# Packed weights, dense features loaded once and transposed on chip, and full-width sums for two of four row groups in a graph network with attention

### Which function is being tuned?

```
N, F = 4096, 256                      # x [4096, 256], adj [4096, 4096] of 0 and 1, float32
# layer 0
A      = (adj != 0)
hidden = x @ W0 + b0
deg    = sum(A, axis=0)
x      = layernorm(x + A @ hidden / deg[:, None])
# layer 1: attention inside graphs; ptr cuts rows 0..2047 in 32 graphs of 64 rows,
# rows 2048..4095 belong to one further group
q, k, v = x @ Wq.T + bq, x @ Wk.T + bk, x @ Wv.T + bv
a       = where(mask, q @ k.T / 16, 0)            # mask[i, j]: same graph
scores  = (a + adj + adj) * where(mask, 1, -1e6)
x       = layernorm(x + (softmax(scores) * mask) @ v)
```

### What was edited?

- `W0` with a broadcast `b0` comes as one array `first`, the three attention weights with `bq` and `bk` as one array `second`, laid out on the host as the chip holds them; `bv` comes broadcast and early.
- `x_t` of groups 0 to 3 is loaded in the place of `xk`, that of groups 4 to 7 stays in `raw`. The separate load of the dense `x` into `xk` is gone; TensorE transposes `x_t` back (`turn_x`, 8 transposes a group, through banks 6 and 7) and ScalarE copies the result over it. The first two block loads no longer wait for the splitting of `x_t`.
- Row groups 0 and 1 are multiplied by `layer0_wide`: the high and the low half of `hid` in one product of 512 columns, into banks 0 to 3 for both row groups. ScalarE copies the high sums out (`take_high`) and VectorE adds the low ones (`add_sums`), which frees the banks; the first product of row group 1, of row group 3 and of row group 2 wait for that.
- 18 more dummy products of 256 columns run ahead of the first real one, and group 0's `hidden` starts with the products that need the high part alone, by halves.

```diff
...
     LAST_DEGREE = STREAM.index(("degree", GROUPS - 1, DG - 1))
-    X_AT = 2
+    TURN_AT = [("product", 1, DG + 1), ("product", 1, DG + 2), ("product", 1, DG + 3), ("product", 3, 0)]
+    TURNED_AT = [("degree", DG + 2, 0), ("degree", DG + 3, 0), ("product", 3, 0), ("product", 3, 1)]
...
-            words = raw_words[:, g * KT * CW:(g + 1) * KT * CW]
+            if g < DG:
+                words = xk[:, GT * g:GT * (g + 1), :].rearrange("p t f -> p (t f)")
+            else:
+                words = raw_words[:, g * KT * CW:(g + 1) * KT * CW]
             return words.rearrange("p (k w) -> p k w", k=KT)
...
-        SUMS_BANK = (0, 2, 2, 0)
+        SUMS_BANK = (0, 0, 2, 0)
         KT_BANK = ((5, 6), (7, 5), (5, 6), (2, 3))
...
         SCORE_BANK = (7, 5, 6, 7, 7, 5, 6, 7)
+        X_BANK = 6
         U_BANK, O_BANK, CONST_BANK, PT_BANK = 0, 1, 5, (6, 7, 2, 3)
...
             sp.dma_start(table_i[:, 0, :], ptr[None, :]).then_inc(ptr_loaded, 16)
-            sp.dma_start(w0f, W0.rearrange("(k p) f -> p k f", p=P)).then_inc(w0_loaded, 16)
+            sp.dma_start(first_in[:], first).then_inc(first_loaded, 16)
             for g in range(GROUPS):
                 sp.dma_start(xt_in(g), x_t[g]).then_inc(xt_loaded[g], 16)
-                if g == 0:
-                    sp.dma_start(b0b[:], b0[None, :].to_broadcast((P, F))).then_inc(b0_loaded, 16)
-            for w, dram in ((wq_in, Wq), (wk_in, Wk), (wv_in, Wv)):
-                sp.dma_start(w, dram.rearrange("(k p) f -> p k f", p=P)).then_inc(weights_loaded, 16)
-            with nc.allow_non_contiguous_dma("short columns"):
-                sp.dma_start(bq_in, bq.rearrange("(k p) -> p k", p=P)).then_inc(weights_loaded, 16)
-                sp.dma_start(bk_in, bk.rearrange("(k p) -> p k", p=P)).then_inc(weights_loaded, 16)
+            sp.dma_start(second_in[:], second).then_inc(weights_loaded, 16)
+            sp.dma_start(bvs[:], bv).then_inc(bv_loaded, 16)
...
                             sp.wait_ge(half_counted, 1)
-                    else:
+                    elif n >= QT:
...
                     slot = raw[:, n % RAW]
-                    if n == X_AT:
-                        for group in LARGE:
-                            sp.dma_start(xk[:, GT * group:GT * (group + 1), :], x[group]).then_inc(x_loaded, 16)
                     if n in INSIDE_AT:
...
             keep_busy(O_BANK, ident[:], ident[:], 12)
+            pe.wait_ge(w0_split, 1)
+            keep_busy(O_BANK, w0_hi[:, 0, 0:P], w0_hi[:, 0, :], 18)
+            def hidden_first():
+                pe.wait_ge(w0_split, 2)
+                both = [(w, k) for w in (w0_hi, w0_lo) for k in range(KT)]
+                for h in range(2):
+                    pe.wait_ge(xt_hi_ready, h + 1)
+                    for q in range(2 * h, 2 * h + 2):
+                        bank, col = hid_bank(0, q)
+                        for i, (w, k) in enumerate(both):
+                            nc.tensor.matmul(ps[:, bank, col:col + F], xT_hi[:, 0, k, q * P:(q + 1) * P], w[:, k, :],
+                                             start=(q % 2 == 0 and i == 0), stop=False, skip_group_check=True)
+                pe.wait_ge(xt_lo_ready, 1)
+                for q in range(GT):
+                    bank, col = hid_bank(0, q)
+                    for k in range(KT):
+                        last = nc.tensor.matmul(ps[:, bank, col:col + F], xT_lo[:, 0, k, q * P:(q + 1) * P], w0_hi[:, k, :],
+                                                start=False, stop=(k == KT - 1), skip_group_check=True)
+                    last.then_inc(hid_done, 1)
             def hidden(g):
-                if g == 0:
-                    pe.wait_ge(w0_split, 2)
                 pe.wait_ge(xt_lo_ready, g + 1)
...
-            for g in range(GROUPS):
+            hidden_first()
+            for g in range(1, GROUPS):
                 hidden(g)
...
-                pe.wait_ge(weights_loaded, 16 * 5)
+                pe.wait_ge(weights_loaded, 16)
                 pe.wait_ge(ones_ready, 1)
...
+            def layer0_wide(k, r, g):
+                pe.wait_ge(at_ready, k + 1)
+                if (r, g) == (1, 0):
+                    pe.wait_ge(sums_free, 2)
+                if (r, g) == (1, GROUPS - 1):
+                    steps = [(q, t) for t in range(GT) for q in range(GT)]
+                else:
+                    steps = [(q, t) for q in range(GT) for t in range(GT)]
+                for q, t in steps:
+                    first, final = g == 0 and q == 0, g == GROUPS - 1 and q == GT - 1
+                    last = nc.tensor.matmul(ps[:, t, :], at[:, k % AT, q, t * P:(t + 1) * P], hid[:, GT * g + q, :],
+                                            start=first, stop=final)
+                    if final and r == 1 and t == 1:
+                        last.then_inc(half_summed, 1)
+                last.then_inc(at_used, 1)
             def layer0_products(k, bank, g):
...
+                def turn_x(r):
+                    if r == 0:
+                        pe.wait_ge(weights_split, 1)
+                    else:
+                        pe.wait_ge(x_turned, r)
+                    for q in range(GT):
+                        for k in range(KT):
+                            last = nc.tensor.transpose(ps[:, X_BANK + q // 2, (q % 2) * F + k * P:(q % 2) * F + (k + 1) * P],
+                                                       xt_in(r)[:, k, q * P:(q + 1) * P], ident[:])
+                    last.then_inc(x_ps, 1)
                 for k, (r, g) in enumerate(ORDER):
...
-                        pe.wait_ge(sums_free, 2 if r == DG - 1 else 4)
+                        pe.wait_ge(sums_free, 3 if r == DG - 1 else 4)
+                    if ("product", r, g) in TURN_AT:
+                        turn_x(TURN_AT.index(("product", r, g)))
                     if (r, g) == (2, DG):
-                        pe.wait_ge(weights_split, 1)
+                        pe.wait_ge(x_turned, DG)
                         transpose_keys(0)
...
                         transpose_keys(2)
-                    layer0_products(k, SUMS_BANK[r], g)
+                    if r < 2:
+                        layer0_wide(k, r, g)
+                    else:
+                        layer0_products(k, SUMS_BANK[r], g)
                     if (r, g) == (0, GROUPS - 1):
...
-            xt_hi(0)
+            act.wait_ge(xt_loaded[0], 16)
+            for h in range(2):
+                half = slice(h * CW // 2, (h + 1) * CW // 2)
+                nc.scalar.copy(xT_hi[:, 0, :, half], xt_in(0)[:, :, half]).then_inc(xt_hi_ready, 1)
             xt_hi(1)
...
+                def take_high(r):
+                    for h in range(QT):
+                        if (r, h) == (1, 0):
+                            act.wait_ge(half_summed, 1)
+                        else:
+                            act.wait_ge(at_used, LAST[r] + 1)
+                        nc.scalar.copy(y[:, GT * r + QT * h:GT * r + QT * (h + 1), :],
+                                       ps[:, QT * h:QT * (h + 1), 0:F]).then_inc(high_sums, 1)
                 def take_sums(r):
...
                     count_degrees(n, r, g)
+                    if item in TURNED_AT:
+                        r = TURNED_AT.index(item)
+                        act.wait_ge(x_ps, r + 1)
+                        nc.scalar.copy(xk[:, GT * r:GT * (r + 1), :],
+                                       ps[:, X_BANK:X_BANK + 2, :].rearrange("p b (t f) -> p (b t) f", f=F)).then_inc(x_turned, 1)
                     if item == ("own", DG, DG - 1):
                         weights_high()
-                        take_sums(0)
+                        take_high(0)
                     if item == ("product", 3, 0):
-                        take_sums(1)
+                        take_high(1)
                     if item == ("product", 2, DG - 1):
...
+                def add_sums(r, h):
+                    dve.wait_ge(high_sums, QT * r + h + 1)
+                    rows = y[:, GT * r + QT * h:GT * r + QT * (h + 1), :]
+                    tt(rows, ps[:, QT * h:QT * (h + 1), F:2 * F], rows, ALU.add).then_inc(sums_free, 1)
                 def layer0_residual(r):
...
                         degrees(n, kind, r, g)
+                    if item == ("own", DG, DG - 1):
+                        add_sums(0, 0)
+                        add_sums(0, 1)
                     if item == ("product", 1, DG):
                         weights_low()
+                    if item == ("product", 3, 0):
+                        add_sums(1, 0)
+                    if item == ("product", 3, 1):
+                        add_sums(1, 1)
                     if item == ("product", 2, 2):
...
                         degrees_counted(1)
-                        dve.wait_ge(x_loaded, 16 * DG)
+                        dve.wait_ge(x_turned, DG)
                         invert_degrees(slice(0, 2 * GT))
...
     groups, tiles = N // chunk, chunk // P
```

(50 more changed lines are left out.)

### What did one profiled run look like?

How to read it: one execution, slowest core, us unless ns; L and a number is a source line. 1 busy time by engine, 2 the same in 40 slices (tenths; PEclk the granted TensorE clock), 3 DMA queues, 4 the chain that set the end, 5 groups by cost and what they waited for, 6 DMA issues and landing times.

```text
span 263.5 us, 4461 instructions; the slowest of 8 cores (257.3 to 263.5 us)
## 1 busy us (share of the span) xinstructions
PE 229.4 (87%) x1710; PEld 222.3 (84%) x1710; DVE 163.2 (62%) x291; ACT 145.7 (55%) x371; POOL 53.2 (20%) x58
## 2 busy tenths in 40 slices
PE   6599999999999999899559999999977749898870
PEld 6598999999999999899559999998966749787860
DVE  2459795535542553243338887648677884899484
ACT  2356628913799561398886359333525245967500
POOL 1049999000000000000000220003005220570002
PEclk9689999999979999999959999999997797997795
DMA  6998999999999989999999999999799899930002
GB/s 107 300 330 264 311 299 323 332 335 341 332 279 321 354 305 276 308 336 341 335 343 323 308 351 317 332 310 353 239 277 317 277 135 252 365 159 1 0 5 85
DMA packets 14877, 71.66 MB, mean 272 GB/s; under 512 B 1922, under 2 KB 5250, under 8 KB 7810
## 3 DMA queue, kind: packets, MB, share of 16 engines
q1 hardware_dynamic: 14850, 71.31, 85.4%
HBM read 70.78 MB, written 0.52 MB: 271 GB/s over the span
## 4 chain that ended last, share of the span: by engine, by line
PE 50%; DMA 19%; DVE 16%; ACT 8%; issue 3%; POOL 3%; SPq 1%; DVEq 0%; POOLq 0%; ACTq 0%
PE ps L658 25%; DMA raw<-in_adj_t 13%; PE ps L602 12%; PE ps L674 7%; DMA sc<-in_adj_own 4%; ACT counted_edges L979 3%; DVE least L1229 3%; PE ps L753 3%; DVE at L1159 2%; DMA raw<-in_x_t 2%; DVE xT_lo L1151 2%; POOL hid L505 1%; DVE own_at L1203 1%; ACT xT_hi L938 1%; ACT sc L1016 1%
## 5 line engine op out<-in xcount | busy, mean ns | idle before, releaser
L658 PE MATMUL ps<-hid,at 128*128 128x256 f32 x1024 | 126.1, 285 | 6.8 <-DVE at L1159 6.7
L658 PEld LDWEIGHTS ps<-hid,at 128*128 128x128 f32 x1024 | 125.0, 194 | 7.5 <-issue 6.0
L1159 DVE TENSOR_SCALAR at<-raw 128x2048 fp32r<-128x2048 f32 x32 | 40.7, 1271 | 44.4 <-DMA raw<-in_adj_t 38.4
L979 ACT ACTIVATE counted_edges<-raw 128x512 uint8<-128x512 f32 x64 | 39.5, 619 | 35.8 <-DVE raw L1209 35.6
L979 ACT ACTIVATE counted_edges<-at 128x512 uint8<-128x512 f32 x72 | 44.5, 621 | 18.9 <-DVE at L1159 18.1
L542 POOL TENSOR_TENSOR rstd<-xmean,consts 128x4 f32<-128x4 f32 (+1 forms) x5 | 4.0, 802 | 147.1 <-DVE xmean L1252 147.1
L505 POOL TENSOR_TENSOR hid<-hsum,hid 128x512 fp32r<-128x512 f32 x16 | 28.6, 1832 | 15.2 <-ACT hid L947 15.2
L1209 DVE TENSOR_SCALAR raw<-raw 128x2048 f32<-128x2048 f32 (+1 forms) x17 | 19.7, 1161 | 14.4 <-DMA raw<-in_adj_t 14.2
L674 PE MATMUL ps<-hid,own_at 128*128 128x256 f32 x128 | 21.0, 336 | 8.2 <-DVE own_at L1203 8.2
L674 PEld LDWEIGHTS ps<-hid,own_at 128*128 128x128 f32 x128 | 20.0, 242 | 9.0 <-DVE own_at L1203 9.0
L602 PE MATMUL ps<-w_hi,xT_hi 128*128 128x256 f32 x64 | 14.4, 309 | 4.5 <-DVE xT_lo L1151 4.4
(11 more groups left out here) (178 smaller groups left out, 289.9 us busy)
## 6 DMA issues: line engine op xcount, KB each, us to landing
raw<-in_adj_t SPq DMA_DIRECT2D x49, 1024.0 KB, 10.9
raw<-in_adj_own SPq DMA_DIRECT2D x6, 1024.0 KB, 14.7
raw<-in_x_t SPq DMA_DIRECT2D x8, 512.0 KB, 10.0
xk<-in_x SPq DMA_DIRECT2D x4, 512.0 KB, 7.5
sc<-in_adj_own SPq DMA_DIRECT2D x4, 512.0 KB, 10.0
raw<-in_adj_t SPq DMA_DIRECT2D x3, 512.0 KB, 6.5
y<-in_adj_t SPq DMA_DIRECT2D x3, 512.0 KB, 14.2
out<-y SPq DMA_DIRECT2D x2, 256.0 KB, 2.4
```

Source lines behind the costliest of these rows:

```text
L658: last = nc.tensor.matmul(ps[:, bank + t // 2, (t % 2) * F:(t % 2 + 1) * F], at[:, k % AT, q, t * P:(t + 1) * P], hid[:, GT * g + q, half ...
L979: last = nc.scalar.activation(counted_edges[:, q, :], edges[:, q, :], ACT.Copy, accum_out=degp[:, GT * g + q, r:r + 1])
L1159: ts(at[:, k % AT], raw[:, n % RAW], 0.0, None, ALU.not_equal).then_inc(at_ready, 1)
```

### How long did it take before?

| what | before |
|---|---|
| median of 3 runs | 265.41 us (263.42 to 265.49) |
| profiled execution, time | 265.28 us |
| its span, slowest core (3) | 263.5 us |
| spans of the 8 cores | 257.3 to 263.5 us |
| mean granted TensorE clock by core | 0.924 to 0.955 |
| busy: TensorE / VectorE / ScalarE / GpSimd | 229.4 / 163.2 / 145.7 / 53.2 us |
| DMA moved | 71.66 MB, mean 272 GB/s |
| chain that ended last, by engine | PE 50%, DMA 19%, DVE 16%, ACT 8% |

### What did the forecast say?

Transfers were taken to bound the kernel where the change acts; 6.3 us for the dropped features and perhaps 1 us for loads, partly lost again, gave 265.4 - 6.5 = 258.9 us, range 254.5 to 263.5.

### Did it help?

The edit cost 2.5% of the run time.

| | before | after |
|---|---|---|
| median | 264.42 us (5 runs) | 271.08 us (5 runs, 270.50 to 271.59) |
| ratio after / before | | 1.0253 (95% interval 1.0204 to 1.0302) |
| profiled execution, time / slowest span | 265.28 / 263.5 us | 270.50 / 268.7 us |
| DMA moved | 71.66 MB | 69.54 MB |
| busy TensorE, slowest core | 229.4 us | 245.3 us |

The account below looks back on a forecast made before the run.

Parts of the forecast that it names:

- Transfers bound the stretch up to 134 us: Up to 134 us: DMA sets the pace; dropping 2.1 MB saves 6.3 us, so row group 2 starts 6 to 7 us sooner.
- The warm-up helps TensorE by up to 2.6 us: From 10 to 18 us: 48 products at clock 0.67 took about 2.6 us more than at full clock.
- TensorE has 5.3 us of slack: Ahead of 134 us: TensorE works only 7.66 of 13 us, leaving 5.3 us to keep up with sooner transfers.
- The wide products save 1 to 3 us a row group, and 32 transposes cost 3.5 us: Row groups 0 and 1: 512-column products perhaps 1 to 3 us shorter each; transposes, 3.5 us, hidden in the slack.
- The bank hand-overs are covered by the own products: Between row groups 0 and 1, 9.26 us of products cover it; ahead of row group 3, a few us of slack.
- The rival that was named: At bank hand-overs VectorE and ScalarE stand; TensorE loses two 3.84 us blocks and 3.5 us: about 268 us; slower 0.05.
- What follows 134 us moves as a whole: From row group 2 on: work is unchanged and shifts by the whole gain, 6.5 us in the sum.

### Why was the prediction wrong?

**Main cause.** The change begins group 0 of `hidden` with the products that need only the high part, before the low part is there. With the rest of the change around it, this leaves most pairs of neighbouring cores (0 and 1, 2 and 3, and so on) at a granted TensorE clock of 0.81 of full speed from 11 to 12 us to about 170 us; such pairs are called cut here. Without the 18 extra dummies, on one chip, the kernel that begins group 0 early took 270.3 us with 10 of 16 pairs cut, and the one with the old group 0 took 262.7 us with 0 of 44. With the dummies, the change took 271.1 us with 16 of 20 pairs cut, and with one wait added that starts group 0 only when its low part is there, 1.0 us later in the mean, 260.5 us with 0 of 16; the kernel before took 264.4 us and had none. All five kernels with the early start had cut pairs (16 of 20, 10 of 16, 9 of 20, 2 of 16, 2 of 44), of the others only one had any (1 of 16; 0 of 136 in four more kernels, 0 of 172 in the kernel before).

**Where the time went.** A block of eight in the first row group took 4.20 us in a cut core and 3.63 in an uncut one, which over 16 wide blocks is 9.1 us. The 256-column blocks took 4.27 instead of 3.84 us, 3.4 us for the first eight of them. The seven later groups of `hidden` took 23.33 / 7 = 3.33 instead of 3.02 us each, 2.2 us. That makes 14.7 us if nothing of it is hidden in waits, and the cut cores ended 267.6 - 254.3 = 13.3 us behind the uncut ones of the same executions. The metric is the slowest core, so a single cut pair costs it all: with narrow sums, executions with one cut pair took 271.0 us and those with none 261.2.

**The steps of the prediction.**

- *Transfers bound the stretch up to 134 us, and 2.1 MB less are worth 6.3 us; row group 2 starts 6 to 7 us sooner.* Too large by a little even where the clock held. With the wait added that starts group 0 late, in the slowest core, the first block of row group 3 started at 112.38 us and took 5.34 us, and three more of 3.84 us bring row group 2 to about 129.2 us, where it started at 134.5 before: 5.3 us sooner (4.4 us in the mean of the eight cores). In a core at 0.81 the transfers waited for TensorE instead.
- *The warm-up helps TensorE by up to 2.6 us; its products then run at full clock.* This step failed and decided the outcome. The sum took the clock as something that can only be won by a denser start, and put its loss at nothing. The dummies did win it: alone on the kernel before they gave 263.3 us and no cut pair. The earlier group 0 lost it: the cut cores ran at 0.81 for some 160 us and ended 13.3 us behind the others.
- *TensorE has 5.3 us of slack.* That slack is counted with the clock as it was before. In a cut core the seven later groups of `hidden` took 2.2 us longer and the first eight blocks 33.61 - 29.04 = 4.6 us, together 6.8 us, so the slack is gone before the first row group ends.
- *The wide products save 1 to 3 us a row group, and 32 transposes cost 3.5 us.* (3.84 - 3.63) x 8 = 1.7 us in uncut cores, within the term; alone on the kernel before the wide products took the time to 262.9 us. Eight transposes took 0.87 us in an uncut core, 3.5 us for the 32, as estimated.
- *The bank hand-overs are covered by the own products, the one ahead of row group 3 costs a few us of slack.* Held in the main: between row groups 0 and 1 neither the chain of a core at 0.81 nor that of the late group 0 shows a wait. Ahead of row group 3 the kernel with the late group 0 pays, in its slowest core: TensorE stood 2.3 us for the second sums ahead of row group 3, which ScalarE copies only behind its degree counting, and then was granted 0.58 and 0.56 of full speed from 112 to 114 and from 114 to 116 us, so that the block took 5.34 us and not 3.84. Together that is 3.8 us. The rival that was named, VectorE and ScalarE standing at the hand-overs, is not what made the change slower, but a small part of it is in the kernel. The chain of that core (start us, us, what):

```profile
106.57 2.57 ACT counted_edges L1038 x8
...
109.93 0.59 ACT y L1048
110.54 0.70 DVE y L1331
...
111.29 1.09 PE ps L851 x8
112.38 5.34 PE ps L697 x32
```

- *What follows 134 us moves as a whole.* Not quite. The kernels with the clock held took 260.5 and 260.6 us, 3.7 and 3.6 us below the kernel before measured beside them (264.2 us), and not 6.5. With the late group 0, of the 5.3 us won at the start of row group 2 in the slowest core, 4.5 are left at its first residual (141.0 us before, 136.5 now) and 3.6 at its third (177.2 and 173.6). In the mean of the eight cores it is less: 4.4 us at row group 2, and 3.6 us at the end of the spans (260.4 and 256.8 us). The chain, further on, shows one thing that took over:

```profile
129.64 2.58 ACT counted_edges L1038 x8
...
132.29 2.57 ACT counted_edges L1038 x8
...
136.53 1.67 DVE xk L1319 x4
...
173.63 1.67 DVE xk L1319 x4
```

ScalarE counts degrees back to back here. VectorE's last product block ahead of the first residual, which waited 2.22 us for a transfer before, waits 2.77 us for these counts. All of this is read from the chain; no run took the counting or the copy of the sums off ScalarE.

**What stays open.** Why a start about 1 us earlier matters. The kernel with the late start and those with 2 of 44 and 1 of 16 pairs cut ran on another chip than those with 10 of 16, 9 of 20 and 0 of 44, and the change was not run beside them; so that it is the time of the start and not the order of group 0's products, and that the other parts of the change raise the frequency (2 of 44 pairs with the early group 0 alone on the kernel before), is likely and not shown. A dip to half clock goes with being spared in the kernels without the dummies: in two profiled executions with the early start the three cut pairs had no core that dipped, and the five spared pairs had one each. With the old group 0 and no dummies all eight cores dipped. But it is not the whole reason: with the dummies and the old group 0, or the late one, no core of the profiled executions dipped up to 18 us, and 1 of 16 and 0 of 16 pairs were cut. With the early start, kernels with wide products had 26 of 36 pairs cut and those with narrow sums (256-column products) and the single load of the dense features 11 of 36, although the cut comes at 11 to 12 us and the first wide product at 35 us; by what way a later product could raise that frequency no run tells, and the executions are few. Nor is it known why a wide block took only 1.16 times as long at 0.81 of full speed. That the cores of a pair fall together was seen in every case. The page "TensorE: Matmul & The Clock Gate" of the Trainium skill (section "Part 1: The HAM clock gate") puts the level of 13/16 down to a limiter of peak current. The runs here show the level and no current.

### What carries over to other kernels?

Look at the clock of every core when a denser start is tried: a core at 0.81 of full speed for 160 us costs far more than the 1 or 2 us that an earlier first product wins. Where the cores of one execution differ by 5% and their clocks with them, change the time at which TensorE's unbroken work begins on all cores, and count the cut pairs over several executions rather than trust one. And a gain in transfers is worth only what the next busy engine lets through: here, with the clock held, TensorE stood 2.3 us for sums that ScalarE copies behind its counting and lost 1.5 us more at a lowered clock, and ScalarE was busy for 12.5 of the 13 us from 121 to 134 us.

### What was not expected of the hardware?

- A granted clock of 0.81 held in single pairs of cores for some 160 us (0.81 in the stretches from 12 to 68 and from 82 to 152 us, 0.74 between, of core 4), with the four other cores near 1.00 and running the same program, 252 to 256 us against 268 to 269.
- It begins with a stretch at full clock behind it: 1.00 from 0 to 10 us in all four cut cores of the profiled execution, but in the four uncut ones too. Without the dummies, no pair in which a core had dipped to between 0.50 and 0.66 by 12 us was cut (five pairs in two executions). Nor was any with equally dense work begun a little later, 0.45 us in the core whose rows are shown.
- At a granted 0.81, eight blocks of wide products took 33.61 us where they took 29.04 at full clock, 1.16 times as long and not 1.23.
- One wait added ahead of group 0, which starts it 1.0 us later in the mean, took the kernel from 271.08 to 260.47 us.
